# Patch spreads split over two DMA queues, and the residual's load moved behind its store

**Trace summary.** One profiled execution on the slowest core, in us unless ns is written; L12 is line 12 of the kernel. 1 busy time (PEld: TensorE's weight loads), 2 busy tenths in 40 slices (PEclk: granted clock), 3 DMA queues, 4 the chain that ended last, 5 costly groups with the idle time before them and its releaser, 6 DMA issues. The chain is left out here.

```text
span 8338.0 us, 211248 instructions
## 1 busy us (share of the span) xinstructions
PE 6754.7 (81%) x86718; PEld 3521.9 (42%) x86718; DVE 2820.0 (34%) x4866; ACT 2284.2 (27%) x4814; POOL 1143.7 (14%) x2116
## 2 busy tenths in 40 slices
PE   0399898989989988989889999996655888875887
PEld 0144444444444444444444444451123566543222
DVE  8522222222222222222222222220026776743444
ACT  0133332333333332333233323321113444431000
POOL 0022222222222222222222222220000000000000
PEclk9999999999999999999999999997777999987888
DMA  8699898989988989889989899988953434433999
GB/s 348 213 222 218 206 223 209 223 197 226 220 207 215 218 201 219 213 202 222 217 201 223 213 226 212 228 208 230 248 166 68 114 93 108 108 89 109 348 347 334
DMA packets 1082414, 1728.62 MB, mean 207 GB/s; under 512 B 196125, under 2 KB 858190, under 8 KB 1033294
## 3 DMA queue, kind: packets, MB, share of 16 engines
q1 hardware_dynamic: 957646, 1314.59, 63.0%
q0 software_dynamic: 100352, 274.89, 12.4%
q10 hardware_dynamic: 23552, 125.85, 4.4%
HBM read 601.98 MB, written 293.86 MB: 107 GB/s over the span
## 5 line engine op out<-in xcount | busy, mean ns | idle before, releaser
L473 PE MATMUL ps_cv<-pa,mats 32*32 32x260 f32 x67584 | 1691.5, 401 | 451.4 <-issue 318.0
L405 POOL DMA_DIRECT2D gp<-gq x2112 | 1143.5, 561 | 4472.9 <-DVE gq L680 3809.9
L497 PE MATMUL ps_out<-gp,wout 128*128 128x256 f32 (+1 forms) x8448 | 1526.3, 386 | 64.6 <-issue 64.0
L680 DVE TENSOR_TENSOR gq<-ps_cv,gq 128x260 f32<-128x260 f32 (+1 forms) x2176 | 753.9, 409 | 2229.9 <-PE ps_cv L473 2226.5
L473 PEld LDWEIGHTS ps_cv<-pa,mats 32*32 32x32 f32 x67584 | 882.8, 105 | 1339.6 <-issue 1122.1
L497 PEld LDWEIGHTS ps_out<-gp,wout 128*128 128x128 f32 (+1 forms) x8448 | 1062.8, 163 | 517.4 <-issue 296.8
L448 PE MATMUL ps_in<-xs,wcur 128*128 128x512 f32 x2048 | 1123.7, 672 | 28.7 <-DVE bcur L722 24.4
L584 ACT ACTIVATE gq<-ps_cv 128x260 f32<-128x260 f32 (+1 forms) x2176 | 645.7, 383 | 1543.8 <-PE ps_cv L473 1525.2
L561 ACT ACTIVATE ha<-ps_in,bcur 128x512 f32<-128x512 f32 x1024 | 652.0, 689 | 1246.9 <-PE ps_in L451 1246.9
L694 DVE TENSOR_TENSOR xr<-ps_out,xr 128x512 f32<-128x512 f32 (+2 forms) x400 | 270.5, 676 | 1706.4 <-PE ps_out L497 1692.1
L957 PE MATMUL ps_o<-oc,w 96*96 96x512 f32 x1024 | 537.1, 686 | 140.3 <-DMA oc<-cat_scratch 112.8
(11 more groups left out here) (147 smaller groups left out, 3620.4 us busy)
## 6 DMA issues: line engine op xcount, KB each, us to landing
pa<-ha SPq DMA_DIRECT2D x2048, 130.0 KB
gp<-gq POOLq DMA_DIRECT2D x2048, 130.0 KB
pa<-ha SPq DMA_DIRECT2D x2048, 129.5 KB
st_x<-x SPq DMA_DIRECT2D x32, 3072.0 KB, 9.7
yin<-y_scratch SPq DMA_DIRECT2D x64, 1536.0 KB, 9.3
oy<-y_scratch SPq DMA_DIRECT2D x64, 1536.0 KB, 14.6
out<-oo ACTq DMA_DIRECT2D x64, 1536.0 KB, 13.9
xs<-x SPq DMA_DIRECT2D x128, 512.0 KB, 4.8
```

The costliest lines, as they stand in the source:

```text
L405: pool.dma_start(gp[q][:, 2 * c + n, pos, 0:w], gq[pos:P:4, c, 4 * n:4 * n + 4, 0:w]).then_inc(g_in[c], 16)
L473: mm = nc.tensor.matmul(ps_cv[i][B * j:B * j + B, 0:w], mats[B * i:B * i + B, dr, 8 * k + u, :], pa[B * i:B * i + B, k, u, dr * W:dr * W + w],
L497: mm = nc.tensor.matmul(out[at, lo * n:(lo + 1) * n].rearrange("p (r qy w) -> p r qy w", qy=1 if tail else 2, w=PC), wout[:, a, P:P + Q] i ...
L680: ins = nc.vector.tensor_tensor(g, ps_cv[i][:, 0:w], g, ALU.mult)
```

**Timings so far.**

| | before |
|---|---|
| median of 3 runs | 8362.47 us (8336.37 to 8385.52) |
| profiled execution, its own time | 8339.84 us |
| its span | 8338.0 us |
| mean granted TensorE clock | 0.912 |
| PE busy | 6754.7 us (81%) |
| DVE busy | 2820.0 us (34%) |
| ACT busy | 2284.2 us (27%) |
| POOL busy | 1143.7 us (14%) |
| DMA, SP's and other hardware queues (q1) | 1314.59 MB, 63.0% of 16 engines |
| DMA, GpSimd's software queue (q0) | 274.89 MB, 12.4% |
| DMA, instructions (q8) | 12.40 MB, 0.7% |
| stretch 400 to 5860 us (first layer) | PE busy 4866.19 us of 5460, clock 0.93, DMA share 0.90 |

**Computes.**

```python
def _dffn(x, w_in, w_dw, fft_w, w_out):
    B, _, H, W = x.shape
    hid = w_in.shape[0]
    h = jnp.einsum('bchw,oc->bohw', x, w_in[:, :, 0, 0])
    hp = h.reshape(B, hid, H // PS, PS, W // PS, PS).transpose(0, 1, 2, 4, 3, 5)
    fr = jnp.fft.rfft2(hp) * fft_w
    hp = jnp.fft.irfft2(fr, s=(PS, PS))
    h = hp.transpose(0, 1, 2, 4, 3, 5).reshape(B, hid, H, W)
    d = lax.conv_general_dilated(h, w_dw, window_strides=(1, 1), padding=((1, 1), (1, 1)), dimension_numbers=('NCHW', 'OIHW', 'NCHW'), feature_group_count=hid)
    x1, x2 = (d[:, :hid], d[:, hid:])
    g = jax.nn.gelu(x1, approximate=False) * x2
    return jnp.einsum('bchw,oc->bohw', g, w_out[:, :, 0, 0])
...
x = x + _dffn(_gn(x), w_in, w_dw, fft_w, w_out)
```

**Patch.** The left column's spreads stay on SP's queue (`spread_left`), the right column's go to GpSimd's queue, behind the gathers of the same half step (`spread_right`). Each has semaphores of its own, and TensorE and ScalarE wait for both. GpSimd no longer waits for its gathers to land; ScalarE waits for them itself before it writes `gq` anew. In SP's step the store of the step before last comes first, then the spreads of c = 0, and then the residual's load, so that eight spreads now stand between the store and the load that waits for it.

```diff
-                def spread_patches(b, t, c):
+                def spread_left(b, t, c):
...
                         if not static(t, 0):
                             sp.wait_ge(edge_done[c], b * (T + 1) + t + (1 + SEED))
-                        for dc in range(2):
-                            n = UNIT - 1 + dc
-                            for f in range(4):
-                                sp.dma_start(pa[4 * dc + f:P:8, k, :, SLOT - n:SLOT], ha[:, k, f, 0:n]).then_inc(pa_in[k], 16)
+                        for f in range(4):
+                            sp.dma_start(pa[f:P:8, k, :, W + 1:SLOT], ha[:, k, f, 0:UNIT - 1]).then_inc(left_in[k], 16)
...
                         more = not (last and static(t, T - 1))
-                        if more:
-                            spread_patches(b, t + 1, 0)
                         if not static(t, 0, 1):
                             store(b, t - 2, q, first=static(t, 2))
+                        if more:
+                            spread_left(b, t + 1, 0)
                         load_residual(b, t, q, first=static(t, 0))
                         if more:
-                            spread_patches(b, t + 1, 1)
+                            spread_left(b, t + 1, 1)
                         if not (last and static(t, T - 3, T - 2, T - 1)):
                             load_x(b, t + 3, 1 - q)
...
+                def spread_right(b, t, c):
+
+                    for side in range(2):
+                        k = 2 * side + c
+                        pool.wait_ge(hat_done, b * (4 * T) + t * 4 + (2 * c + side + 1 + SEED))
+                        pool.sem_inc(pool_turn, 1)
+                        if not static(t, 0):
+                            pool.wait_ge(edge_done[c], b * (T + 1) + t + (1 + SEED))
+                            pool.sem_inc(pool_turn, 1)
+                        for f in range(4):
+                            pool.dma_start(pa[4 + f:P:8, k, :, W:SLOT], ha[:, k, f, :]).then_inc(right_in[k], 16)
...
-                    pool.wait_ge(g_in[c], b * GIN + t * SET + (SET // 2 if tail else SET))
-                    pool.sem_inc(g_free[c], 1)
...
                         for c in range(2):
-                            gather_gates(b, t, q, c)
+                            for n in range(2):
+                                gather_gates(b, t, q, c, n)
+                            if not (last and static(t, T - 1)):
+                                spread_right(b, t + 1, c)
...
                     if n == 0 and not tail:
-                        pe.wait_ge(pa_in[k], b * (SET * T) + t * SET + SET)
+                        pe.wait_ge(left_in[k], b * (SET * T // 2) + t * (SET // 2) + SET // 2)
+                        pe.wait_ge(right_in[k], b * (SET * T // 2) + t * (SET // 2) + SET // 2)
...
                     if n == 0:
-                        act.wait_ge(g_free[c], b * (T + 1) + t + SEED)
+                        if static(t, 0):
+                            act.wait_ge(out_done, b * OUT + SEED)
+                        else:
+                            act.wait_ge(g_in[c], b * GIN + t * SET)
```

More of the change, by code:

```diff
@@ L258, in layer0 @@
         y_out = [sem(f"y_out{p}") for p in range(2)]
-        pa_in = [sem(f"pa_in{k}") for k in range(4)]
+        left_in = [sem(f"left_in{k}") for k in range(4)]
+        right_in = [sem(f"right_in{k}") for k in range(4)]
         g_in = [sem(f"g_in{c}") for c in range(2)]
-        g_free = [sem(f"g_free{c}") for c in range(2)]
         weights_set = sem("weights_set")
@@ L384, in _ @@
                 for c in range(2):
-                    spread_patches(0, 0, c)
+                    spread_left(0, 0, c)
                 images(sp, image)
@@ L391, in _, with gather_gates @@
             def _(pool):
-                for c in range(2):
-                    pool.sem_inc(g_free[c], SEED)
-                def gather_gates(b, t, q, c, tail=False):
+                def spread_right(b, t, c):
[8 more added lines that the diff above has]
+                            pool.dma_start(pa[4 + f:P:8, k, :, W:SLOT], ha[:, k, f, :]).then_inc(right_in[k], 16)
+                def gather_gates(b, t, q, c, n, tail=False):
                     w = W if tail else UNIT
-                    for n in range(2):
-                        pool.wait_ge(gate_done, b * ROUNDS + t * 4 + (2 * c + n + 1 + SEED))
+                    pool.wait_ge(gate_done, b * ROUNDS + t * 4 + (2 * c + n + 1 + SEED))
+                    pool.sem_inc(pool_turn, 1)
+                    if n == 0:
+                        pool.wait_ge(out_done, b * OUT + (0 if static(t, 0, 1) else t * 3 - 3) + SEED)
                         pool.sem_inc(pool_turn, 1)
[L401 to L405, removed]
-                    pool.wait_ge(g_in[c], b * GIN + t * SET + (SET // 2 if tail else SET))
-                    pool.sem_inc(g_free[c], 1)
+                    for pos in range(2 if tail else 4):
+                        pool.dma_start(gp[q][:, 2 * c + n, pos, 0:w], gq[pos:P:4, c, 4 * n:4 * n + 4, 0:w]).then_inc(g_in[c], 16)
                 def image(b, last):
@@ L411, in step @@
                         for c in range(2):
-                            gather_gates(b, t, q, c)
+                            for n in range(2):
+                                gather_gates(b, t, q, c, n)
+                            if not (last and static(t, T - 1)):
+                                spread_right(b, t + 1, c)
                     def tail():
                         for c in range(2):
-                            gather_gates(b, T, 0, c, tail=True)
+                            for n in range(2):
+                                gather_gates(b, T, 0, c, n, tail=True)
                     loop_steps(pool, step, tail)
+                pool.wait_ge(zeroed, 1)
+                for c in range(2):
+                    spread_right(0, 0, c)
                 images(pool, image)
@@ L556, in evacuate @@
                     if not (isinstance(b, int) and b == 0 and static(t, 0)):
-                        act.wait_ge(pa_in[k], b * (SET * T) + t * SET)
+                        act.wait_ge(left_in[k], b * (SET * T // 2) + t * (SET // 2))
+                        act.wait_ge(right_in[k], b * (SET * T // 2) + t * (SET // 2))
                     act.wait_ge(prod_done, b * (4 * T) + (t * 4 + 2 * (k % 2) + k // 2 + 1) + SEED)
```

**Forecast.** TensorE was taken to bound the first layer, DMA engines close behind. Half of the 4.05 us first pause back over 48 pairs gave 96 us as upper case, about 65 us likeliest: 8,297 us, range 8,190 to 8,420 us.

**Effect.** Run time went up by 1.0%.

| | before | changed |
|---|---|---|
| median | 8355.43 us (8336.37 to 8385.52, 4 runs) | 8441.22 us (8438.0 to 8446.31, 4 runs) |
| ratio, 95% interval | | 1.0101 (1.0073 to 1.0128) |
| span of the profiled execution | 8338.0 us | 8440.4 us |
| first layer, span of its instructions | 5329 us | 5390 us |
| second layer's planes (`layer1_planes`, code not touched) | 1493 us | 1531 us |

A forecast was written before the change was run, and what follows sets the result against it.

The forecast's parts named there:

- TensorE bounds the layer: First layer: 73 of about 82 us per two steps are matmul work, 8.4 us pauses; DMA engines close behind.
- The changed queues hold up nothing by themselves, GpSimd has room: First layer's steps: 16 more spreads make GpSimd busy 9 us of a 41 us step; TensorE waits for none by name.
- The two steps even out, so the first pause gives half of itself back: Looped pairs: DMA shares 1.02 and 0.77 even out; half of the 4.05 us pause returns, 96 us upper, 65 us likeliest.
- The rest, 73 us of a pair, is matmul work, which the change leaves alone: First layer's pair of steps, about 82 us: all but 8.4 us of pauses is matmul work, unaffected by the change.
- The 400 us of pauses: First layer: some 48 looped pairs of steps over eight images, with pauses of 8.4 us in a pair.
- may be a late patch set: Loop's start: only the 4.05 us pause may be TensorE waiting for late patches, after the slow store issued at 3317.29 us.
- The way to the other side: Two full queues delay TensorE's instruction loads, 1.5 us on three pauses, 215 us at worst; half gives 8,470 us; slower: 20%.

**Why the prediction was wrong.**

**The main cause.** TensorE's own instructions arrived later. It reads its code in pages of 16,384 bytes over the same DMA engines as the data, and passes a page in 4.2 to 9.3 us. With the right column's spreads sent from GpSimd's queue and SP's spreads sent behind the store, one page that had waited 1.50 us for its turn waited 5.44 us (middle values), and the 64 matmuls at its border took 2.30 us instead of 1.44 on average. In the first layer, where the transfers were moved, the loss is this one: with the same TensorE code and everything still in SP's queue the layer took 5294 us, in the changed kernel 5390 and 5401 us in two profiles. Leaving out the right column's spreads, code unchanged, took the page's wait down to 1.23 us, removed the pauses inside the steps and brought the layer to 5090 us; that run takes a quarter of the layer's traffic away, so part of its gain is not this change's loss.

**TensorE bounds the layer, by matmuls and by pauses marked "issue": right.** Its idle time between matmuls of the layer was 520 us before and 553 us after. Of the layer's 61 us, 33 are this and the rest is time in which it counts as busy, 4776 us before and 4804 after. The clock does not explain the rest: the layer's granted clock was 0.94 before and 0.95 after, and 6,041 of its 80,144 matmuls started at the 1.2 GHz level before and 4,697 after. The busy time grew in the groups at the new stalls, since the first 0.4 us or so of a stall count as a matmul's busy time.

**The changed queues hold up nothing by themselves, GpSimd has room: right, and beside the point.** GpSimd was busy 26% of the time after 14%. SP's wait for the store went from 489.9 us in 4,000 to 35.3.

**"The two steps even out, so the first pause gives half of itself back": this step failed.** It was the whole gain, 65 us. The pause ahead of the loop's first matmul averaged 3.67 us before and 3.61 after, and the one behind it grew from 2.90 to 3.42 us. The steps stayed uneven, 0.82 and 0.94 of the DMA engines' time over all looped pairs after 0.84 and 1.00. SP's wait for the store had looked like waste; it fell at the moment when TensorE jumps back to the loop's start and needs two pages at once. With only the order changed, and the wait gone, the two pauses at the loop's start grew to 4.42 and 4.39 us and the kernel took 8369.09 us instead of 8345.08. Over the runs the first pause roughly follows the DMA engines' mean share in the 6 us before TensorE goes on: 0.75 with 3.67 us before the change, 1.05 with 4.42 for the order alone, 0.81 with 3.61 for the whole change, 0.62 with 1.74 for the change with the old order, 0.35 with 1.27 with the right column left out. In the changed kernel SP's eight spreads and GpSimd's eight start just there:

```profile
3211.54 8.17 SPq L346 DMA_DIRECT2D pa<-ha  x8
...
3214.52 4.21 POOL L401 DMA_DIRECT2D pa<-ha  x8
```

TensorE stood still from 3213.35 to 3219.68 us. In the kernel before, SP issued nothing from 3320.20 to 3328.35 us, around the jump. That the quiet moment itself was what helped is borne out by these shares, not shown alone: no run put a wait back with nothing else.

**"The rest, 73 us of a pair, is matmul work, which the change leaves alone": this failed too.** The sum knew three pauses of a pair and let only the first one move. The change put new stalls at page borders inside the steps, where the kernel before had hardly any; these cost 82 us over the 48 pairs, more than the whole gain that was forecast, while the pair's end gave 62 us back. The 400 us of pauses were also taken from one pair: all 48 have 318.

**The first pause "may be a late patch set": not borne out.** Before the change it ended 1.85 to 2.31 us after a page had landed in all 40 cases of the looped steps, in the changed kernel 1.93 to 3.36 us in 37. The semaphores settle it for both. The patches that TensorE waits for there had landed at least 7.17 us before it went on, and 8.09 us in the changed kernel, while the longest of these pauses were 4.90 and 6.33 us. So they had always landed before the pause began, and no other semaphore it waited for came in during one. Why the pause ends up to 3.36 us behind the page in the changed kernel stays open.

**The way to the other side had the right mechanism and the wrong size.** It said that two full queues make the instruction loads wait longer, 1.5 us more on each of three pauses, for 8,470 us, and got too small a chance, 20%. That 8,470 lies near the measured 8441.22 is luck: those three pauses did not grow by such amounts. All pauses over 0.3 us in the looped steps sum to 318 us before and 317 after. One of them, of 1.68 us in 38 of 48 pairs, shrank to 0.64 us in 11, while new ones came at other page borders, 26 of 0.90 us, 20 of 0.6 to 0.9 us and 6 of 2.50 us. That sum hides the stalls' first parts: from start to start the looped steps took 28 us more, 82 at the three borders inside the steps and 62 less at the pair's end. The steps outside the loop and the tails of the eight images took 32 us more, 29 of it in pauses (202 to 231 us).

**Not foreseen: code that nobody touched became slower.** Of the 102 us between the two profiles, 38 lie in the second layer's planes. With only the semaphores split and no transfer moved, the planes took 1533 us instead of 1493 and the first layer 35 us less, and the kernel as a whole the same (ratio 1.0003, 0.9986 to 1.002). So the shift of the code by itself makes none of the measured 1.0%, if it adds to the rest in the changed kernel as it does alone; but it makes a reading of stretches misleading if it isn't tested by itself.

Splitting the loss by parts: order alone +0.26%, split with GpSimd's wait taken out +0.42% (the wait alone +0.22%, hardly clear of noise), together +0.84% and +1.01% in two timings. Whether the split costs because there are two queues, because the same transfers are asked for sooner, or because GpSimd's queue moves them in packets of four times the size (4,160 bytes and not 1,040) was not tried. The last is a rival that no run here rules out: a page would wait behind longer packets.

**What to carry to other kernels.**

Where TensorE runs long unrolled bodies of small matmuls in a loop, look at the pauses marked "issue" and at the instruction queue's packets: if each pause ends just behind one, the code is a customer of the DMA engines, and a change that sends data earlier or from more queues can make it late. A queue's wait that holds back nothing on the critical path is not worth removing, and may be keeping the engines free when the loop jumps back. Look at many passes of the loop before taking one for typical, and measure a stall from start to start and not by the idle time alone. Before reading a difference in a stage that wasn't touched, run the added waits alone: a few instructions more move the page borders of all that follows.

**What the runs showed of the hardware that I had not expected.**

- A page of code of 16,384 bytes moved in 1.26 us on average in the kernel before, but waited 0.7 to 5.4 us to start (middle values at three borders in six kernels), depending on the data traffic around it.
- TensorE went on about 1.5 us after the page had landed, 1.1 to 1.8 us at nearly all borders inside the loop, and 1.85 to 3.36 us behind the jump to the loop's start, where two pages come.
- GpSimd's queue recorded packets of 4,160 bytes for the same spreads that SP's queue moved in packets of 1,040 bytes at 81 ns. Its gathers use packets of that size too; all of them together took 259 ns on average in the changed kernel, which is 65 ns for 1,040 bytes, and the gathers alone 244 ns before. The first layer's share of DMA time fell from 0.89 to 0.84 while the layer became slower: the mean share did not tell how long one packet waits.
- ScalarE too seems to pay for code pages: with a few instructions added in the first layer, the second layer's planes had 28.3 us of pauses of ScalarE in five places and 25 more pages on q14. That these pages are the cause is inferred.
